# A recommendation tower on one core: three 16-sample units first and one last, stores on ScalarE's queue, both transposes beside the replicas

**Profiler page.** How to read it: one execution, slowest core, us unless ns; L and a number is a source line. 1 busy time by engine, 2 the same in 40 slices (tenths; PEclk the granted TensorE clock), 3 DMA queues, 4 the chain that set the end, 5 groups by cost and what they waited for, 6 DMA issues and landing times.

```text
span 214.8 us, 4303 instructions
## 1 busy us (share of the span) xinstructions
PE 181.0 (84%) x1710; PEld 115.4 (54%) x1710; DVE 145.4 (68%) x102; ACT 79.3 (37%) x262; POOL 102.6 (48%) x100
## 2 busy tenths in 40 slices
PE   0005777498989895899999999999999999999996
PEld 0003756275756562466665766666676665656541
DVE  1001818496979781999898988989899895910213
ACT  3000143505352623244444464353546444340310
POOL 3778778787777787777877777000000000000000
PEclk9999999979999999699999999999999999999999
DMA  4265384947576779959959959949990000000000
GB/s 119 63 161 161 93 253 107 235 146 192 163 187 152 167 175 248 230 123 249 271 141 248 253 133 241 291 132 279 266 240 16 0 5 0 3 0 0 0 0 0
DMA packets 30869, 30.86 MB, mean 144 GB/s; under 512 B 16801, under 2 KB 24609, under 8 KB 30850
## 3 DMA queue, kind: packets, MB, share of 16 engines
q1 hardware_dynamic: 23650, 29.31, 51.0%
q0 software_dynamic: 3072, 0.79, 3.9%
q10 hardware_dynamic: 4128, 0.49, 1.5%
HBM read 29.01 MB, written 1.57 MB: 142 GB/s over the span
## 4 chain that ended last, share of the span: by engine, by line
PE 55%; POOL 23%; issue 9%; DMA 7%; DVE 5%; SPq 1%; DVEq 0%
PE x_ps L315 26%; POOL emb L191 23%; PE x_ps L291 7%; PE ring L303 5%; DMA emb<-table,idx_sb 4%; PE ps L347 4%; PE x_ps L413 3%; DVE z L219 3%; PE x_ps L396 2%; DMA rx<-x_rows 2%; PE ring L354 2%; PE ps L333 2%; PE ps L324 2%; PE ring L407 2%; DMA ids_sb<-ids 1%
## 5 line engine op out<-in xcount | busy, mean ns | idle before, releaser
L219 DVE TENSOR_TENSOR z<-ring,ax 128x2048 f32<-128x2048 f32 (+1 forms) x51 | 107.7, 2159 | 25.4 <-PE ring L303 25.4
L191 POOL DMA_INDIRECT emb<-table,idx_sb x96 | 102.4, 1067 | 31.8 <-issue 29.0
L315 PE MATMUL x_ps<-z,w_sb 128*64 128x256 f32 (+1 forms) x816 | 97.1, 383 | 5.6 <-DVE z L219 5.6
L315 PEld LDWEIGHTS x_ps<-z,w_sb 128*64 128x64 f32 x816 | 56.8, 144 | 33.8 <-issue 14.4
L291 PE MATMUL x_ps<-z,w_sb 128*64 128x256 f32 (+1 forms) x204 | 25.8, 392 | 21.8 <-DVE z L205 21.8
L473 ACT ACTIVATE bd<-ps,mask_sb 128x96 f32<-128x96 f32 (+1 forms) x136 | 34.2, 441 | 17.5 <-PE ps L324 17.5
L205 DVE TENSOR_TENSOR z<-ax,rx 128x1536 f32<-128x1536 f32 (+1 forms) x17 | 28.1, 1654 | 18.3 <-DMA ax<-x_rows 13.0
L428 ACT ACTIVATE x_sb<-x_ps 128x256 f32<-128x256 f32 (+1 forms) x34 | 12.6, 372 | 60.8 <-PE x_ps L291 40.3
L291 PEld LDWEIGHTS x_ps<-z,w_sb 128*64 128x64 f32 x204 | 15.1, 147 | 29.1 <-issue 18.9
L303 PE MATMUL ring<-x_sb,sel_sb 32*128 32x256 f32 (+1 forms) x272 | 19.1, 397 | 1.6 <-ACT x_sb L428 1.2
L428 ACT ACTIVATE g_sb<-ps 128x416 f32<-128x416 f32 (+1 forms) x17 | 8.4, 497 | 26.4 <-PE ps L347 26.4
(11 more groups left out here) (29 smaller groups left out, 36.8 us busy)
## 6 DMA issues: line engine op xcount, KB each, us to landing
rx<-x_rows SPq DMA_DIRECT2D x22, 384.0 KB
ax<-x_rows SPq DMA_DIRECT2D x22, 384.0 KB
rx<-x_rows SPq DMA_DIRECT2D x20, 192.0 KB
ax<-x_rows SPq DMA_DIRECT2D x20, 192.0 KB
emb<-table,idx_sb POOLq DMA_INDIRECT x96, 3.1
w_sb<-w SPq DMA_DIRECT2D x2, 384.0 KB, 5.0
x0c<-x_rows SPq DMA_DIRECT2D x15, 48.0 KB
x_rows<-emb SPq DMA_DIRECT2D x11, 48.0 KB, 5.3
```

What stands on the lines that cost most here:

```text
L191: nc.gpsimd.indirect_dma_start(out=emb[:, g, :], out_offset=None, in_=table[:, :], in_offset=bass.IndirectOffsetOnAxis(ap=idx_sb[:, g:g + ...
L219: nc.vector.tensor_tensor(z2[:, u % 2, i, 0:J * n * D].rearrange("p (j s n) -> p j s n", j=J, s=2), right[:, :, :, 0:n // 2 * D], left, AL ...
L315: mm = nc.tensor.matmul(x2_ps[s * H:(s + 1) * H, 0:ns], w1_sb[:, i, j], z2[:, u % 2, i, at], start=(i == 0 and j == 0), stop=(i == I - 1 a ...
```

**Timings so far.**

| what | before |
|---|---|
| time, median of 3 runs (lowest to highest) | 216.65 us (214.99 to 217.16) |
| time of the profiled execution | 217.52 us |
| span of the profiled execution | 214.8 us |
| mean granted TensorE clock | 0.984 |
| TensorE matmuls, busy | 181.0 us (84%) |
| VectorE, busy | 145.4 us (68%) |
| ScalarE, busy | 79.3 us (37%) |
| GpSimd (96 gathers), busy | 102.6 us (48%) |
| data moved | 30.86 MB, mean 144 GB/s |

**Reference program.**

```python
e = jnp.stack([tbl_f[ids[:, f]] for f in range(24)], axis=1)     # (512, 24, 16)
Xk = X0 = e
for W in (W0, W1, W2):
    Wr = W.reshape(24, Xk.shape[1], 64)
    Xk = jnp.einsum('bfd,bhd,fho->bod', X0, Xk, Wr)
    outs.append(Xk.sum(axis=2))
z = jnp.concatenate(outs, axis=1)
h = jnp.concatenate([z, dense_ctx], axis=1)
h = jnp.maximum(h @ W_top1 + b_top1, 0.0)
h = jnp.maximum(h @ W_top2 + b_top2, 0.0)
y = h @ W_top3
```

**Modification.** The sizes become three units of 16, fourteen of 32 and one of 16 (18 units). All stores go on ScalarE's queue, at places of its program set by two tables, but for the second half of unit 0's, which is on SyncE's; the two orders of a store have semaphores of their own, and unit 0 loads `ax` before `rx`. The order with `main2`'s last third late holds from unit 0 on. x0 is turned by a transpose into `ps7` instead of a matmul into `ps6`; x2 of the unit before is turned beside it, ahead of the replicas; the outer sums come one unit later.

```diff
-SIZES = [16] * 2 + [32] * 15
+SMALL = 3
+SIZES = [16] * SMALL + [32] * 14 + [16]
-ACT_STORES = {0: 2, 1: 3, 2: 4, 3: 5}
-FIRST_STORES = 2
-OWN_STORES = FIRST_STORES + len(ACT_STORES)
-LATE = 2
 SWITCH = 5
-PIECES = [2] * 2 + [4] * 4 + [2] * 11
+FIRST_STORES = 3
+START_STORES = {1: 3, 5: 7, 6: 8, 10: 13, 11: 14}
+MID_STORES = {2: 4, 3: 5, 4: 6, 6: 9, 7: 10, 8: 11, 9: 12, 11: 15, 12: 16, 13: 17}
+PIECES = [1] + [2] * 2 + [4] * 4 + [2] * 11
...
-        def store(eng, u):
+        def store(eng, u, parts=(0, 1)):
...
-            eng.dma_start(dst[0], src).then_inc(stored[u], 16)
-            eng.dma_start(dst[1][:, :, 0:2 * D], src[:, :, D:3 * D]).then_inc(stored[u], 16)
-            eng.dma_start(dst[1][:, :, 2 * D:3 * D], src[:, :, 0:D]).then_inc(stored[u], 16)
+            if 0 in parts:
+                eng.dma_start(dst[0], src).then_inc(stored[u], 16)
+            if 1 in parts:
+                eng.dma_start(dst[1][:, :, 0:2 * D], src[:, :, D:3 * D]).then_inc(stored_again[u], 16)
+                eng.dma_start(dst[1][:, :, 2 * D:3 * D], src[:, :, 0:D]).then_inc(stored_again[u], 16)
...
+                if u == 0:
+                    by_u()
+                    by_v()
+                else:
+                    by_v()
+                    by_u()
...
-            for u in range(OWN_STORES):
-                load(u)
-            store(sp, OWN_STORES)
-            for u in range(OWN_STORES, UNITS):
-                if u + 1 < UNITS:
-                    store(sp, u + 1)
+            store(sp, 0, parts=(1,))
+            for u in range(UNITS):
                 load(u)
...
                 layer2(u, 0)
                 layer2(u, 1)
-                if LATE <= u <= SWITCH:
+                if u <= SWITCH:
                     layer1(u + 1)
...
                 layer2(u, 2)
-                if u < LATE:
-                    layer1(u + 1)
...
-                mm = nc.tensor.matmul(ps6[:, 256:256 + I * 32], x0i[:].rearrange("p b d -> p (b d)"),
-                                      eye_sb[0:I * 32, 0:I * 32], start=True, stop=True)
+                if u >= 2:
+                    pe.wait_ge(g_copied, u - 1)
+                mm = nc.tensor.transpose(ps7[:, 4 * GC:4 * GC + I * 32], x0i[:].rearrange("p b d -> p (b d)"),
+                                         eye_sb[0:I * 32, 0:I * 32])
...
             for u in range(UNITS):
-                if u > LATE:
+                if u >= 1:
                     main2(u - 1, 2)
                 if SWITCH < u < LAST:
                     main1(u + 1)
-                if u > LATE:
-                    x2_by_column(u - 1, u)
                 main2(u, 0)
-                if u >= 1:
-                    outer_sums(u - 1)
+                if u >= 2:
+                    outer_sums(u - 2, u)
+                if u == LAST:
+                    x2_by_column(u - 1)
+                    x0_by_column(u)
                 main2(u, 1)
-                if LATE <= u <= SWITCH:
-                    main1(u + 1)
-                x0_by_column(u)
-                if u < LATE:
-                    main2(u, 2)
-                    x2_by_column(u, u)
+                if u <= SWITCH:
                     main1(u + 1)
                 if u < LAST:
+                    if u >= 1:
+                        x2_by_column(u - 1)
+                    x0_by_column(u)
                     replicate(u + 1)
+            outer_sums(LAST - 1, UNITS)
             main2(LAST, 2)
...
-            for u in range(FIRST_STORES):
+            store(act, 0, parts=(0,))
+            for u in range(1, FIRST_STORES):
                 store(act, u)
             x1_copy(0)
             for u in range(UNITS):
-                if u in ACT_STORES:
-                    store(act, ACT_STORES[u])
-                if u > LATE:
+                if u in START_STORES:
+                    store(act, START_STORES[u])
+                if u >= 1:
                     x2_copy(u - 1)
                 if SWITCH < u < LAST:
                     x1_copy(u + 1)
-                if u > LATE:
+                x0_sort(u)
+                if u >= 2:
+                    g_copy(u - 2)
+                if u in MID_STORES:
+                    store(act, MID_STORES[u])
+                if u <= SWITCH:
+                    x1_copy(u + 1)
+                if u >= 1:
                     x2t_copy(u - 1)
-                x0_sort(u)
-                if u >= 1:
-                    g_copy(u - 1)
-                if LATE <= u <= SWITCH:
-                    x1_copy(u + 1)
-                if u < LATE:
-                    x2_copy(u)
-                    x2t_copy(u)
-                    x1_copy(u + 1)
                 bd_build(u)
+            g_copy(LAST - 1)
             x2_copy(LAST)
```

More of the change, by code:

```diff
@@ L104, in dlrm_tower @@
         stored = [sem("stored_%d" % u) for u in range(UNITS)]
+        stored_again = [sem("stored_again_%d" % u) for u in range(UNITS)]
         ax_in = [sem("ax_in_%d" % b) for b in range(AXB)]
@@ L142, in load, with by_v, by_u @@
                 rows = rows_of(u)
-                sp.wait_ge(stored[u], 48)
-                if u >= RXB:
-                    sp.wait_ge(z1_done, u - RXB + 1)
                 piece = m // PIECES[u]
                 parts = [slice(k * piece, (k + 1) * piece) for k in range(PIECES[u])]
[L148 to L155, removed]
+                def by_v():
+                    sp.wait_ge(stored[u], 16)
+                    sp.wait_ge(stored_again[u], 32)
+                    if u >= RXB:
+                        sp.wait_ge(z1_done, u - RXB + 1)
+                    for at in parts:
+                        src = rows[:, at].rearrange("v (a n) -> v a n", a=1).to_broadcast([V, U, piece])
+                        sp.dma_start(rx[:, u % RXB, at], src).then_inc(rx_in[u % RXB], 16)
+                def by_u():
+                    sp.wait_ge(stored[u], 16)
+                    if u >= AXB:
+                        sp.wait_ge(z2_done, products(u - AXB, I - 1))
+                    for at in parts:
+                        src = rows[0:U, at].rearrange("(a u) n -> a u n", a=1).to_broadcast([V, U, piece])
+                        sp.dma_start(ax[:, u % AXB, at], src).then_inc(ax_in[u % AXB], 16)
+                if u == 0:
[4 more added lines that the diff above has]
+                    by_u()
                 if u >= XCB:
@@ L247, in _ @@
                     dve.wait_ge(s1_done, LAST)
-                    s1_by_sample(0, SIZES.count(SIZES[0]))
-                    s1_by_sample(SIZES.count(SIZES[0]), LAST)
+                    s1_by_sample(0, SMALL)
+                    s1_by_sample(SMALL, LAST)
                 layer2(u, 2)
-                if u < LATE:
-                    layer1(u + 1)
                 if SWITCH <= u < LAST - 1:
@@ L323, in x0_by_column, with x2_by_column @@
                     pe.wait_ge(bd_done, u)
-                mm = nc.tensor.matmul(ps6[:, 256:256 + I * 32], x0i[:].rearrange("p b d -> p (b d)"),
-                                      eye_sb[0:I * 32, 0:I * 32], start=True, stop=True)
+                if u >= 2:
+                    pe.wait_ge(g_copied, u - 1)
+                mm = nc.tensor.transpose(ps7[:, 4 * GC:4 * GC + I * 32], x0i[:].rearrange("p b d -> p (b d)"),
+                                         eye_sb[0:I * 32, 0:I * 32])
                 mm.then_inc(x0_turned, 1)
-            def x2_by_column(u, built):
+            def x2_by_column(u):
                 pe.wait_ge(x2_copied, u + 1)
-                if built:
-                    pe.wait_ge(bd_done, built)
+                if u >= 1:
+                    pe.wait_ge(x2t_copied, u)
                 for g in range(SIZES[u] // 16):
@@ L335, in x2_by_column, with outer_sums @@
                 tp.then_inc(x2_turned, 1)
-            def outer_sums(u):
+            def outer_sums(u, built):
                 groups = SIZES[u] // 16
-                pe.wait_ge(bd_done, u + 1)
+                pe.wait_ge(bd_done, built)
                 pe.wait_ge(x2t_copied, u + 1)
@@ L387, in _ @@
             mlp_in_a(1, 0, BODY)
-            x2_by_column(LAST, UNITS)
+            x2_by_column(LAST)
             mlp_in_a(2, 0, BODY)
-            outer_sums(LAST)
+            outer_sums(LAST, UNITS)
             mlp_in_a(3, 0, BODY)
@@ L468, in bd_build @@
                     act.wait_ge(g_done, u - 1)
-                src = ps6[:, 256:256 + I * 32].rearrange("p (i x) -> p i x", i=I)[:, :, 0:q * U]
+                src = ps7[:, 4 * GC:4 * GC + I * 32].rearrange("p (i x) -> p i x", i=I)[:, :, 0:q * U]
                 src = src.rearrange("p i (n w) -> p n i w", w=4)
@@ L497, in _ @@
                     x1_copy(u + 1)
-                if u > LATE:
-                    x2t_copy(u - 1)
-                x0_sort(u)
-                if u >= 1:
-                    g_copy(u - 1)
-                if LATE <= u <= SWITCH:
-                    x1_copy(u + 1)
-                if u < LATE:
-                    x2_copy(u)
-                    x2t_copy(u)
-                    x1_copy(u + 1)
```

(5 more changed lines are left out.)

**Outcome.** Slower: a run takes 4.4% more time than it did.

| | before | after |
|---|---|---|
| time, median (lowest to highest) | 216.91 us (214.99 to 217.94) | 226.9 us (225.09 to 229.06) |
| ratio of after to before, 95% interval | | 1.044 (1.032 to 1.057) |
| span of the profiled execution | 214.8 us | 227.2 us |
| mean granted TensorE clock | 0.984 | 0.970 |

The account below looks back on a forecast made before the run. The prediction took TensorE to bound the kernel from about 90 us, with gains in earlier gaps and each unit's work: 5 + 5 - 1.4 + 1 + 3.5 + 1 = 14 us, from 216.65 to about 203 us, range 197 to 211 us.

Parts of the forecast that it names:

- With the stores on ScalarE's queue, a load waits for its own store alone: 5 us off: SyncE's order: a load stands behind the next unit's store, which waits for a gather; moving stores wins 5 us.
- The way to the slower side: ScalarE stands for gathers, held 4 us at each store of units 3 to 7: 223 us; chance of slower 0.08.
- The first units: TensorE's waits at the start: a third small unit and the later units' order from the start save 5 us.
- the forecast's 1.4 us for one more unit: TensorE: one additional unit costs about 1.4 us through shorter matmuls.
- The x0 transpose: x0 turn on TensorE: one transpose replaces two passes of 0.39 us; 0.2 us in each of 18 units, 3.5 us.
- The divided first store: Start of the kernel: splitting the first store should save 1 us.
- The tail: End of the kernel: the shorter last unit saves about 1 us.

**Why the prediction was wrong.**

**The main cause.** The change made the kernel 4.4% slower (226.9 us against 216.9 us), because its stores go out too late. They stand at fixed places in ScalarE's program, most of them behind a copy of the outer sums, and so a unit's data leaves only when TensorE has come to that place, though it was gathered long before. The store of unit 9 was issued at 88.78 us, 20 us after the issue of its last gather; with the stores earlier it went out at 74.84 us, as soon as the gather had landed. Store, load and layer 1 then lie on the path, 14.0 us from the store's issue to layer 1's start, and with the rest of the loop (products, outer sums and their copy, then a later unit's store) the pace is 10.6 us a unit where 8.87 us were possible. Three runs show it. With only the stores moved earlier on the same queue the kernel took 216.8 us, with only the stores placed as before, most of them on SyncE, 212.5 us. Only these late stores put into the kernel before made that take 226.9 us.

**"With the stores on ScalarE's queue, a load waits for its own store alone: 5 us off" was the step that failed.** It is true that a load no longer stands behind the next unit's store. But the step asked only what stands behind the store, not when ScalarE reaches it. SyncE's waits for stores grew from 22.2 us to 90.7 us. The wait of about 5 us did not go either: TensorE still waited 2.94 + 1.10 us at that place. Behind it came a slow pace for five units, 11 us, and a drop of the clock, some 3 us. Put into the kernel before alone, this part cost 10 us where it was to win 5 us.

**The way to the slower side was named with the wrong mechanism.** The prediction saw ScalarE standing for gathers, at 223 us. That the time came out near there was luck: the changed kernel's list of waits shows ScalarE waiting for TensorE's results, 57.7 us for x1 alone, and its stores were late, not blocked. Standing for gathers is what happened when the tables were moved an iteration earlier: one x1 copy was held 5.68 us, TensorE waited 7.7 us for copies held so, and that run is 4.3 us slower than the one with the stores on SyncE. Both come from one fact of these traces: ScalarE issues a store neither before the waits ahead of it in its program are over (unit 9's went out 0.01 us after the copy of outer sums ahead of it began) nor before the store's own wait is, and the copies behind wait along. The Trainium skill, "DMA: Bandwidth & Descriptors", section "Anatomy of one DMA — SWDGE (gpsimd) path", says that a semaphore wait of a DMA is taken by the issuing engine's sequencer before dispatch; the trace agrees, with those 5.68 us of a standing ScalarE. The same page of the Trainium skill, section "Rules for kernel authors", advises to issue a DMA early and wait for it late. Moving the stores an iteration earlier bore that out with 8 to 10 us, up to the point where ScalarE had to stand.

**The first units were forecast to win 5 us less 1.4 us, and little of it shows.** The sizes won nothing: with the stores placed as before, the new sizes took 212.5 us and the old ones 212.9 us, each 0.988 of the kernel before. Nor does a row show the forecast's 1.4 us for one more unit: TensorE was busy 173.7 us with the new sizes and 174.6 us with the old. A third small unit gives TensorE its work sooner, but the first 32-sample unit's data comes no sooner: in the changed kernel its store was issued at 27.27 us, 6.4 us after its last gather, its load at 30.14 us, and layer 1 began at 39.47 us, so TensorE waited 4.18 us there. The order of later units, now from the start, brought TensorE ahead, and the lead was waited away. With the old sizes and the stores placed as before, unit 5's `main2` began at 70.37 us instead of 74.12 us, but unit 6's at 88.47 us instead of 90.29 us, because unit 7's load, whose layer 1 stands ahead of it, went out at 75.17 us instead of 76.15 us, both times behind a store that stood for a gather. In the kernel before, the chain of waits runs through GpSimd's gathers up to 66 us, one every 1.25 us, and nothing in the change makes them faster. Taking waits in TensorE's rows as gains, without asking when the data would be there, was the mistake.

**The x0 transpose was right, and a little undersized.** It was put at 0.2 us a unit; it took 0.09 us where the two passes had taken 0.39 us, 0.3 us less. Where TensorE has no gaps the whole new order takes 8.87 us a unit instead of 9.33 us. Over about nine units from 90 to 170 us, where the run with the stores placed as before has no gap, these 0.46 us a unit make 4 us by estimate, as much as that run wins in all (2.6 us by the ratio, 4.4 us between the medians). Where TensorE waits for data, shorter work only makes the wait longer.

**The divided first store did its part:** TensorE's first matmul began at 17.19 us instead of 18.17 us. No run shows that this 1 us reaches the end; the wait at the first 32-sample unit stands behind it.

**The tail was forecast to win 1 us, and by its waits lost about one.** The last unit is small, but its outer sums and those of the unit before now crowd its end. TensorE waits 0.48, 0.34, 0.75 and 0.29 us there, 1.86 us in all, for ScalarE's copies, `bd` and a VectorE copy; before it waited 0.48 + 0.23 us. With a last unit of 32 and the new order it waited 0.63, 0.33 and 0.27 us, so about half of the loss is the order's. In the changed kernel's timeline:

```profile
198.35 0.27 PE L336 MATMUL ps<-eye_sb,x0i 96*128 96x96 f32 x1 [0.34 <-ACT g_sb L440]
...
200.40 0.94 PE L359 MATMUL ps<-bd,x2t 128*64 128x104 f32 x16 [0.75 <-ACT bd L485]
...
202.49 1.90 PE L366 MATMUL ring<-in_a,wt1a_sb 128*128 128x496 f32 x4 [0.29 <-DVE in_a L272]
```

**What to carry to other kernels.**

Before a transfer goes onto a computing engine's queue, compare two times in the trace: when its data is ready, and when that engine will get to the instruction. Too late and the transfer joins the compute's own loop; too early and the engine's copies stand behind the wait. A queue with little else to do holds up only the transfers behind it while it waits. That is not free, as a gap of 1.90 + 1.10 us (5.79 us with the old sizes) stayed on TensorE, but here it was worth 4.3 us against the better of two tables.

**What was not expected of the hardware.**

The granted clock did not follow the length of the last gap. In the changed kernel, after a gap of 4.18 us (37 to 41 us) twelve matmuls took 2.83 us instead of about 1.5 us, and after 2.78 + 0.91 us (136 to 141 us) sixteen took 3.68 us instead of 1.95 us: a granted clock of 0.50, the lower of the two levels, 1.2 GHz. After a gap of only 2.20 us, at 64 us, it fell too: twelve took 2.17 us, at 0.67 on average. After a gap of 2.94 us and one of 1.10 us, both between 80 and 87 us, the clock stayed at 1.00, 2.4 GHz, and the same matmuls took 1.52 and 1.95 us.

```profile
64.21 2.17 PE L301 MATMUL x_ps<-z,w_sb 128*64 128x256 f32 x12 [2.20 <-DVE z L217]
...
83.46 1.52 PE L301 MATMUL x_ps<-z,w_sb 128*64 128x256 f32 x12 [2.94 <-DVE z L217]
```

A store on ScalarE's queue does not wait for the end of all the work ahead of it. Unit 8's stands behind eight `bd` copies in the program, of which only the first has a wait; it was issued 0.01 us after that one began, and the next copy began later.

```profile
77.71 0.43 ACT L485 ACTIVATE bd<-ps,mask_sb 128x96 f32<-128x96 f32 x1
77.72 0.37 ACTq L135 DMA_DIRECT2D x_rows<-emb  x1
77.93 0.44 ACT L485 ACTIVATE bd<-ps,mask_sb 128x96 f32<-128x96 f32 x1
```
